# Second attention: sum over the heads as four adds on GpSimd, product with the reciprocal on VectorE

**Profiler page.** The page is one execution under the profiler, slowest core; times in us unless marked ns, Lnnn a source line. Parts: engine busy times, 40 slices in busy tenths (PEclk is TensorE's granted clock), DMA queues, the critical chain, the costliest instruction groups (busy, mean ns, idle before and its releaser), DMA issues. The chain is left out here.

```text
span 1858.9 us, 37944 instructions
## 1 busy us (share of the span) xinstructions
PE 1573.3 (85%) x13374; PEld 1254.1 (67%) x13374; DVE 1312.9 (71%) x2335; ACT 884.3 (48%) x1879; POOL 1055.3 (57%) x738
## 2 busy tenths in 40 slices
PE   4799999999968868888888888758589999999996
PEld 2567777776646635555555555438479999999996
DVE  3487777778858818889889889965955555565553
ACT  1566666666623234434444444312035555555553
POOL 3767666675135405555555555640057777777774
PEclk9899999999979968889889888865689999999998
DMA  6555645646100043233342242219157777777774
GB/s 202 162 180 144 184 157 157 190 138 186 59 29 0 0 116 84 82 88 84 79 95 74 79 98 72 63 38 407 49 170 206 208 222 211 209 208 218 215 220 117
DMA packets 113211, 255.59 MB, mean 137 GB/s; under 512 B 12480, under 2 KB 72128, under 8 KB 106880
## 3 DMA queue, kind: packets, MB, share of 16 engines
q1 hardware_dynamic: 72432, 151.31, 27.8%
q0 software_dynamic: 37440, 102.26, 20.1%
q10 hardware_dynamic: 3280, 1.25, 0.3%
HBM read 193.70 MB, written 61.08 MB: 137 GB/s over the span
## 5 line engine op out<-in xcount | busy, mean ns | idle before, releaser
L1102 POOL TENSOR_TENSOR c_pr<-c_pr,c_rden 128x1024 f32<-128x1024 f32 x128 | 301.0, 2352 | 279.1 <-DVE c_rden L1152 279.1
L1027 ACT ACTIVATE c_pr<-c_ps_s 128x1024 f32<-128x1024 f32 x128 | 131.4, 1027 | 252.5 <-PE c_ps_s L1263 252.5
L1147 DVE TENSOR_REDUCE c_den<-c_pr 128x64 f32<-128x1024 f32 x128 | 245.9, 1921 | 3.2 <-DVE c_stats L1167 2.3
L1911 PE MATMUL e_ps_h<-e_rowsT,e_w_high 128*128 128x256 f32 x1248 | 239.7, 285 | 2.8 <-DMA e_w_low<-weights_low,low_at 2.8
L1927 PE MATMUL e_ps_y<-e_w_high,e_hT 128*128 128x256 f32 x1248 | 231.6, 285 | 10.5 <-DMA e_w_low<-weights_low,low_at 10.1
L336 ACT ACTIVATE a_pr<-a_ps_s,a_nmx 128x256 f32<-128x256 f32 x512 | 202.5, 493 | 56.0 <-DVE a_nmx L475 55.9
L1133 DVE TENSOR_REDUCE c_mxb<-c_ps_s 128x64 bf16<-128x1024 f32 x128 | 151.9, 1187 | 95.6 <-PE c_ps_s L1254 93.3
L1744 ACT ACTIVATE e_h<-e_ps_h,e_b_now 128x256 f32<-128x256 f32 x312 | 129.7, 466 | 169.8 <-PE e_ps_h L1911 152.0
L1911 PEld LDWEIGHTS e_ps_h<-e_rowsT,e_w_high 128*128 128x128 f32 x1248 | 201.5, 193 | 3.5 <-issue 3.5
L1927 PEld LDWEIGHTS e_ps_y<-e_w_high,e_hT 128*128 128x128 f32 x1248 | 191.1, 189 | 14.6 <-issue 14.3
L1802 POOL DMA_INDIRECT e_w_low<-weights_low,low_at x156 | 163.6, 1048 | 63.0 <-issue 35.7
(11 more groups left out here) (225 smaller groups left out, 3434.4 us busy)
## 6 DMA issues: line engine op xcount, KB each, us to landing
a_w_whole<-in_w SPq DMA_DIRECT2D x16, 1024.0 KB, 7.4
weights_low<-a_w_low SPq DMA_DIRECT2D x16, 1024.0 KB, 5.5
w<-in_w SPq DMA_DIRECT2D x8, 2048.0 KB, 22.5
k_parts<-a_k_parts SPq DMA_DIRECT2D x16, 384.0 KB, 2.6
q_parts<-a_q_parts SPq DMA_DIRECT2D x16, 384.0 KB, 4.0
a_k_stacked<-k_parts SPq DMA_DIRECT2D x16, 384.0 KB
a_q_stacked<-q_parts SPq DMA_DIRECT2D x16, 384.0 KB, 4.6
k_parts<-c_k_parts SPq DMA_DIRECT2D x16, 384.0 KB, 2.6
```

The source lines that it names most:

```text
L1027: act.activation(pr[:, i, :, HQ * u:HQ * (u + 1)], ps_s[:, u, :, :], ACT.Exp, scale=SCALE).then_inc(e_ready, 1)
L1102: pool.tensor_tensor(pr[:, i, :, qs], pr[:, i, :, qs], rden[:, (2 * i + u) % DENS, :].unsqueeze(1).to_broadcast([P, H, HQ]), ALU.mult)\
L1147: dve.tensor_reduce(den_n, pr[:, i, :, HQ * u:HQ * (u + 1)].rearrange("p h q -> p q h"), AX.X, ALU.add)\
L1911: last = pe.matmul(ps_h[:, f, :], w1_pair((w_high, w_low)[a], p)[:, c, P * (f % 2):P * (f % 2 + 1)], rowsT[b][:, c, :], start=c == 0 and ( ...
```

**Timings so far.**

| what | value |
|---|---|
| time, median of 3 runs | 1859.12 us (1858.66 to 1860.63) |
| profiled execution | 1860.85 us, its span 1858.9 us |
| busy over the span | PE 85%, DVE 71%, POOL 57%, ACT 48% |
| 860 to 940 us (second attention), of 80 us | PE 64.93, DVE 68.42, ACT 35.07, POOL 44.95 us busy |
| granted TensorE clock, 860 to 940 us | 0.87 of full speed |
| VectorE waits for TensorE's scores, 750 to 1150 us | 45.8 us in 18 waits, longest 4.3 us |
| TensorE waits for the context's DMA, 750 to 1150 us | 32.3 us in 12 waits, longest 2.8 us |
| TensorE waits for VectorE's maxima, 750 to 1150 us | 11.1 us in 11 waits |

**Task.**

```python
q = _split_heads(query @ Wq.T + bq)
k = _split_heads(key @ Wk.T + bk)
v = _split_heads(value @ Wv.T + bv)
scores = jnp.einsum('bhqd,bhkd->bhqk', q, k) / jnp.sqrt(jnp.float32(D_K))
probs = jax.nn.softmax(scores, axis=1)
attn = jnp.einsum('bhqk,bhkd->bhqd', probs, v)
...
return combined @ Wo.T + bo
```

**Modification.** GpSimd now sums the exponentials over the heads as a tree of four adds with 8, 4, 2 and 1 heads' worth of output (512, 256, 128 and 64 elements per partition), with a semaphore between the steps, in a new buffer `tree`. VectorE takes the reciprocal of that sum, and multiplies `pr` with it. VectorE's reduction over the heads is gone, and so is GpSimd's product. The order of VectorE's work (maximum of one half unit, then reciprocal and product of the one two before it) stays.

```diff
+        tree = sb("tree", [P, 2, HP, HQ])
...
-            def probabilities(b, i, u):
-
-                qs = slice(HQ * u, HQ * (u + 1))
-                pool.wait_ge(rden_ready, b * N + 2 * i + u + 1)
-                pool.tensor_tensor(pr[:, i, :, qs], pr[:, i, :, qs],
-                                   rden[:, (2 * i + u) % DENS, :].unsqueeze(1).to_broadcast([P, H, HQ]), ALU.mult)\
-                    .then_inc(pr_ready, 1)
+            def add_heads(b, i, u, early):
+
+                n = b * N + 2 * i + u
+                now, e = tree[:, u, :, :], pr[:, i, :, HQ * u:HQ * (u + 1)]
+                pool.wait_ge(e_ready, n + 1)
+                pool.tensor_tensor(now, e[:, 0:8, :], e[:, 8:16, :], ALU.add).then_inc(tree_ready, 1)
+                pool.wait_ge(tree_ready, 3 * n + 1)
+                pool.tensor_tensor(now[:, 0:4, :], now[:, 0:4, :], now[:, 4:8, :], ALU.add).then_inc(tree_ready, 1)
+                pool.wait_ge(tree_ready, 3 * n + 2)
+                pool.tensor_tensor(now[:, 0:2, :], now[:, 0:2, :], now[:, 2:4, :], ALU.add).then_inc(tree_ready, 1)
+                if not early:
+                    pool.wait_ge(rden_ready, n - DENS + 1)
+                pool.wait_ge(tree_ready, 3 * n + 3)
+                pool.tensor_tensor(den[:, (2 * i + u) % DENS, :], now[:, 0, :], now[:, 1, :], ALU.add).then_inc(den_ready, 1)
...
             def denominators(b, i, u, early, rows=None):
 
                 n = b * N + 2 * i + u
+                if not early:
+                    dve.wait_ge(pr_ready, n - DENS + 1)
                 if rows:
                     wait_stats(*rows)
-                if not early:
-                    dve.wait_ge(pr_ready, n - DENS + 1)
-                dve.wait_ge(e_ready, n + 1)
-                den_n, rden_n = den[:, (2 * i + u) % DENS, :], rden[:, (2 * i + u) % DENS, :]
-                dve.tensor_reduce(den_n, pr[:, i, :, HQ * u:HQ * (u + 1)].rearrange("p h q -> p q h"), AX.X, ALU.add)\
-                    .then_inc(den_ready, 1)
+                dve.wait_ge(den_ready, n + 1)
+                dve.reciprocal(rden[:, (2 * i + u) % DENS, :], den[:, (2 * i + u) % DENS, :]).then_inc(rden_ready, 1)
                 if rows:
                     aggregate(*rows)
-                dve.wait_ge(den_ready, n + 1)
-                dve.reciprocal(rden_n, den_n).then_inc(rden_ready, 1)
+                qs = slice(HQ * u, HQ * (u + 1))
+                dve.wait_ge(rden_ready, n + 1)
+                dve.tensor_tensor(pr[:, i, :, qs], pr[:, i, :, qs],
+                                  rden[:, (2 * i + u) % DENS, :].unsqueeze(1).to_broadcast([P, H, HQ]), ALU.mult)\
+                    .then_inc(pr_ready, 1)
```

More of the change, by code:

```diff
@@ L942, in attend_heads @@
         s_ps, max_ready, shifted = sem("s_ps"), sem("max_ready"), sem("shifted")
-        e_ready, den_ready, rden_ready = sem("e_ready"), sem("den_ready"), sem("rden_ready")
+        e_ready, tree_ready = sem("e_ready"), sem("tree_ready")
+        den_ready, rden_ready = sem("den_ready"), sem("rden_ready")
         pr_ready, pv_done = sem("pr_ready"), sem("pv_done")
@@ L1108, in body @@
                     for u in range(2):
-                        probabilities(b, i, u)
+                        add_heads(b, i, u, first and i < 2)
                 if not first:
```

**Forecast.** VectorE was taken to set the pace between stalls; with product and tree one after another, about 4.0 us against 3.7 a half unit, 16 x 6 x 0.27 = 26 us slower. Predicted 1883 us, range 1845 to 1925 us.

**Effect.** Run time went up by 1.1%.

| | before | after |
|---|---|---|
| median, us | 1859.72 (1858.66 to 1860.63, 4 runs) | 1882.30 (1873.96 to 1889.91, 4 runs) |
| ratio, 95% interval | | 1.0113 (1.0089 to 1.0137) |
| span of the profiled execution, us | 1858.9 | 1881.6 |
| VectorE's first maximum to its last row add, us | 694.1 to 1240.0: 545.9 | 692.6 to 1264.3: 571.7 |

The kernel became 22.6 us slower (1882.30 less 1859.72; the quotient of these two medians is 1.0121, inside the interval). All of it lies in the second attention, which grew by 25.8 us in the profiled executions; what follows it took 618.9 and 617.3 us.

The account below looks back on a forecast made before the run.

Parts of the forecast that it names:

- The price of a half unit: Second attention: product and tree in turn take about 4.0 us a half unit against 3.7, priced as 0.27 us more.
- waits of GpSimd: Second attention: half units that lie in the stall, outside some six of eight in a batch, were charged nothing.
- the gain that was at stake on the other side: Second attention: products fall mostly into GpSimd's idle time, VectorE needs 3.1 us, TensorE takes over; about 20 us back, 1840 us.
- the exclusion: VectorE and GpSimd, both with two-input work: one waits until the other's instruction ends; VectorE's 512-element add takes 1.49 for 0.68 us.
- VectorE sets the pace before, TensorE is close behind: Second attention before the change: VectorE works without a gap between stalls, 3.7 us a half unit; TensorE busy 65 of 80 us.
- the 4 us that it used: Second attention before the change: a batch of 34 us is some 4 us of stall and 30 us of VectorE.
- Product and tree come one after another at about 4.0 us a half unit: Second attention: 2.85 us of tree plus 1.25 us of product, less what falls into gaps, against 3.7 us before.
- 2.85 us forecast: GpSimd's tree alone: adds of 1.16 + 0.62 + 0.35 + 0.25 us and 0.4 to 0.5 us of gaps, 2.8 to 2.9 us.
- Six of eight half units pay 0.27 us, 26 us in all: Second attention: 16 x 6 x 0.27 = 26 us slower; the other half units of a batch lie in the stall.
- VectorE now waits for the tree: Second attention: VectorE also waits for GpSimd's tree, and the earlier end of its work in a batch is worth nothing; no size given.

**Why the prediction came out as it did.**

The prediction said 1883 us, the kernel took 1882.3 us. Its mechanism was right: the two engines block each other, and GpSimd becomes the pace. That the number came out so closely is partly luck. The price of a half unit was too high, waits of GpSimd were taken to be free, and the gain that was at stake on the other side was priced at less than half.

**The main cause.** Product and adds exclude each other. VectorE's product reads both inputs from SBUF (where `pr`, `rden` and `tree` lie), GpSimd's adds do too, and the one that comes second waits until the other's instruction ends: in the steady stretches the product takes 1.62 for 1.22 us and the add of 256 elements 1.59 for 0.72 us. GpSimd's half unit goes from 2.95 us alone to 3.80 us, and to 3.86 us in the mean of all 128 outside its waits. VectorE needed 3.47 us for one before, and 3.77 us in the mean with the row sums. So GpSimd sets the pace. With the product replaced by an instruction of the same length with one input from SBUF, GpSimd's adds fell from 464 to 354 us and the whole kernel from 1882.3 to 1810.3 us. The Trainium skill, SBUF — State Buffer, section "Who interferes with whom", says that a VectorE instruction with two SBUF inputs contends with a GpSimd instruction that reads SBUF, that the ports they share are an exclusive lock, and that a `tensor_reduce` never contends on this chip. The traces agree: each is held to within 0.14 us of the end of the other, and the add isn't blocked beside a reduction (727 ns).

**The evidence for it.** The prediction took the exclusion from a VectorE add of 512 elements that takes 0.68 us "where GpSimd is idle" and 1.49 us beside GpSimd's work. That the two exclude each other was right, that GpSimd was idle was not: in the channel mix, where the add takes 0.68 us, GpSimd isn't idle. Its own product of two SBUF inputs starts 0.16 us after VectorE's add in 15 of 16 batches, and takes 1417 ns there against 1038 ns in the one case with no such add beside it. The add was first, and GpSimd paid. From the timeline of the kernel before:

```profile
551.87 1.42 POOL L773 TENSOR_TENSOR b_kk<-b_relu 128x512 f32<-128x512 f32 x1 [3.14 <-DVE b_relu L839]
```

**VectorE sets the pace before, TensorE is close behind.** The first half held: with VectorE's sum cut from 1.92 to 1.25 us (10 of 16 heads summed) and nothing else touched, the kernel before took 1812.1 us, 47 us less. What the second half was worth was mis-sized. The prediction priced what a shorter VectorE could bring at 20 us, as TensorE was busy 65 of 80 us. But TensorE's busy time stretches and shrinks with its clock: busy 261 us of 320 us before and with the shorter sum, it got through 3015 matmuls in the one and 3302 in the other, at a mean granted clock of 0.88 and 0.95. In the profiled executions VectorE saved 83 us outside its waits and waited 32 us more for TensorE; the forecast of 20 us would have needed some 60 us of such waits. How much of that is owed to the higher clock was not separated. The 93 us that the prediction names as VectorE's waits at the start of the batches also hold 36.5 us ahead of the second attention; the stalls are the other 57 us, 3.5 us a batch, near the 4 us that it used.

**Product and tree come one after another at about 4.0 us a half unit.** The measured period is 3.80 us. The tree by itself came to 2.95 us against 2.85 us forecast (1.26, 0.72, 0.45 and 0.32 us for the four adds, against 1.16, 0.62, 0.35 and 0.25 us), but the product holds GpSimd up for 0.87 us only, not for its whole 1.22 us: 0.08 us of it fall into the gap between two adds, and at either end the recorded lengths overlap by some 0.13 us. The stage's row sums, 0.24 us a half unit of VectorE's time before, now mostly fit into its waits.

**Six of eight half units pay 0.27 us, 26 us in all.** The stage grew by 25.8 us, the kernel by 22.6 us, but not in this way. Outside the waits for others GpSimd took 3.86 us a half unit, where VectorE had taken 3.77 us: 0.1 us for each of all 128, 12 us. The prediction took 0.27 us for 96 of them (from 4.0 less 3.7 us, which as rounded would give 29 us). The rest is idle time that it held to be free: GpSimd waits 66 us for exponentials within the second attention, 2.6 to 4.1 us at each stall, where VectorE had waited 57 us for scores, 9 us more; and the first tree starts 3.5 us after the first maximum. The remaining 1 us lies at the end. So the two sums agree by luck. That GpSimd's idle time costs could be seen by itself: with VectorE's product one half unit later, the blocked time stayed the same (465 us of adds) while GpSimd's waits within the second attention fell by 50 us, to 16 us. The second attention was 48.7 us shorter and the kernel took 1843.7 us.

**VectorE now waits for the tree.** It does: 43 us of busy time saved, 46.5 us of waits for the tree's last add in 78 half units.

So the balance is: about 47 us gained from the shorter VectorE, nothing that these runs resolve lost by the tree as such (1810.3 us with the tree and no blocking, 1812.1 us with the short sum and no tree), and about 72 us lost by the exclusion, of which 39 us come back when GpSimd is given a half unit of work in hand. With eight heads in the tree and the product as it was, the blocking was still 82 us on GpSimd and the kernel took 1810.0 us: it isn't the collisions as such that cost, but that tree and blocked time together exceed VectorE's half unit. TensorE limits the kernels near 1810 us in part, so that a smaller cost of the collisions may hide there.

**What to carry to other kernels.**

Before work is moved from VectorE to GpSimd, look at what VectorE keeps: if it has two inputs in SBUF, its time and GpSimd's add up, and the sum of both has to stay below the pace of the loop. The same operation elsewhere in the trace, where it meets GpSimd's work and where it doesn't, gives the price before anything is run; look also at what GpSimd's instruction takes there, since the one that starts second pays. Waits that lie before the stage have to be taken off the sums of idle time: they were 36 us of VectorE's 93 us here. And an engine that has become the pace needs an item of work in hand when the others stall: one more half unit between VectorE's maximum and its product was worth 39 us here, and the same edit cost 19 us in the kernel before, where GpSimd had slack.

**What the runs showed of the hardware.**

The order of the lengths on GpSimd can turn round: the add of 256 elements took 1512 ns in the mean, the one of 512 ahead of it 1338 ns, because VectorE's product fell into its start in 116 of 128 cases. The four adds without a collision took 1257, 722, 453 and 318 ns for 512, 256, 128 and 64 elements, 2.1 ns for each element and 0.18 us on top, with 0.08 us between dependent ones.

Of two instructions that exclude each other, the one that starts second pays, on either engine: VectorE's product took 1.62 for 1.22 us behind GpSimd's first add, GpSimd's second add 1.59 for 0.72 us behind the product, and in the channel mix GpSimd's product of 512 elements 1417 for 1038 ns behind VectorE's add, which kept its 680 ns.

TensorE's mean granted clock from 780 to 1100 us was 0.84 at 1882 us, 0.88 at 1860 us, 0.91 at 1844 us and 0.95 at 1810 us, for the same kinds of matmuls. The clock and the pace rise together; which drives the other isn't shown by these runs. In the kernel after, the eight matmuls of a projection took 3.78 us behind a wait of 2.7 us for the context's transfer (766 us, granted clock 0.50, the lower of the two levels, 1.2 GHz), and 1.89 us in the middle of the batch (777 us, granted clock 1.00, 2.4 GHz).
